# A gated delta-rule transformer block: the chunk solve on raw keys, token copies on two engines, roots on ScalarE

### What does this kernel compute?

```python
h = layernorm(x) * (1 + ca) + sa                 # rows sa, ca, ga, ... come from silu(c) @ wmod
# attention 1: 16 heads of 8, a recurrence over 512 tokens
q = l2norm(q); k = l2norm(k)                     # a / max(|a|, 1e-12), per head and token
alpha = sigmoid(h @ Wg.T + bg); beta = sigmoid(h @ Wb.T + bb)
S = a_t * (S - b_t * (S k_t) k_t^T) + b_t * v_t k_t^T
o = S q_t
x = x + ga * (outs @ Wout.T)
h = layernorm(x) * (1 + cb) + sb
# second block: rmsnorm, softmax attention, rmsnorm, a mixture of 8 experts (top 2) and a shared one
x = x + gb * ffn(h)
```

### What was edited?

The solve takes the keys as they leave the transposition (`k_raw`). The inverse square sum of the keys goes into the rows' factors (`bts`, `bgs`), the inverse norm into the values' factor (`btr`), and the queries' inverse norm into `dmq` and `gq`. The products of pairs of keys read one operand from PSUM bank 0, where the transposition left it; the summed query squares go to bank 7, and the sums of query and key products to bank 3. The decay diagonals go to banks 0 and 1 by ScalarE copies, not by matmuls. Six of the first output factors are added behind the last transfer term. The roots of both layer norms and of the RMS norm go from GpSimd's power to a ScalarE square root and a DVE reciprocal. The modulation matmuls precede the transposition of the normalised x. Two of four token copies go to DVE. The transpositions of the segment starts and the identity matmuls of `x_tok` go ahead of the carries. The matmuls that only keep PE running are fewer.

```diff
-    WARM_NORM = 4
-    DIAGONALS_AT = 5
     KK_NEAR = 2
-    WARM_KK = 2
-    FACTORS_AFTER = (0, 0, 1, 1, 2, 1, 1, 2)
+    FACTORS_AFTER = (0, 0, 0, 0, 0, 1, 1, 6)
...
+        WARM_NORM = ((None, 0, 2, T), (s_xf, 1, 1, T), (s_rms, NT, 2, P))
...
-            root(s_var, NT, mv[:, :, 1], 0, rstd[:, :], s_rstd)
...
-            pool.tensor_tensor(bdm[:, :, :, :], dm[:, :, :, :], gl[:, 1, :].rearrange("p (n i) -> p n i", i=C).unsqueeze(3).broadcast_to([P, N, C, C]), ALU.mult).then_inc(s_rhs, 1)
...
-            pool.wait_ge(s_kn, 1)
-            pool.tensor_tensor(wz[:, :, :, DH:R], kn[:, :, :].rearrange(n3, i=C),
-                               bgm[:, :, :].unsqueeze(3).broadcast_to([P, N, C, DH]), ALU.mult).then_inc(s_rhs, 1)
-            pool.tensor_tensor(kd[:, :, :, :], kn[:, :, :].rearrange(n3, i=C),
+            pool.wait_ge(s_kraw, 1)
+            pool.tensor_tensor(kd[:, :, :, :], k_raw[:, :, :].rearrange(n3, i=C),
                                dm[:, :, C - 1, :].unsqueeze(3).broadcast_to([P, N, C, DH]), ALU.mult).then_inc(s_kd, 1)
+            pool.wait_ge(s_kscaled, 1)
+            pool.tensor_tensor(bdm[:, :, :, :], dm[:, :, :, :], over_rows(bts[:, :]).broadcast_to([P, N, C, C]), ALU.mult).then_inc(s_rhs, 1)
+            pool.tensor_tensor(wz[:, :, :, DH:R], k_raw[:, :, :].rearrange(n3, i=C),
+                               bgs[:, :, :].unsqueeze(3).broadcast_to([P, N, C, DH]), ALU.mult).then_inc(s_rhs, 1)
             pool.wait_ge(s_qraw, 1)
-            pool.wait_ge(s_rnorm, 1)
-            link(pool.tensor_tensor(qn[:, :, :], q_raw[:, :, :], ss[:, 1, :].unsqueeze(1).broadcast_to([P, DH, L]), ALU.mult))
             for d in range(DH):
...
-            pool.tensor_tensor(qg[:, :, :, :], qn[:, :, :].rearrange(n3, i=C),
-                               gm[:, :, :].unsqueeze(3).broadcast_to([P, N, C, DH]), ALU.mult).then_inc(s_qg, 1)
+            pool.wait_ge(s_qscaled, 1)
+            link(pool.tensor_tensor(dmq[:, :, :, :], dm[:, :, :, :], over_rows(roots[:, 1, :]).broadcast_to([P, N, C, C]), ALU.mult))
+            pool.tensor_tensor(qg[:, :, :, :], q_raw[:, :, :].rearrange(n3, i=C),
+                               gq[:, :, :].unsqueeze(3).broadcast_to([P, N, C, DH]), ALU.mult).then_inc(s_qg, 1)
...
+            act.wait_ge(s_const, 1)
+            act.activation(pause[:, :], eps_wide[:, 0, 0:1], ACT.Sqrt)
+            act.wait_ge(s_var, NT)
+            act.activation(above[:, :], mv[:, :, 1], ACT.Sqrt, bias=eps_wide[:, 0, 0:1]).then_inc(s_std, 1)
...
-            for g in (0, 2):
+            for g in range(3):
                 act.wait_ge(s_proj, g + 1)
...
-            for i in range(2):
-                act.wait_ge(s_lanes, i + 1)
-                act.activation(sq[:, i].rearrange("p d t -> p (d t)"), bank(i), ACT.Square).then_inc(s_sq, 1)
-            act.wait_ge(s_ss, 1)
-            act.activation(ss[:, 0, :], ss[:, 0, :], ACT.Sqrt).then_inc(s_norm, 1)
+            act.wait_ge(s_lanes, 1)
+            act.activation(k_raw[:, :, :].rearrange("p d t -> p (d t)"), bank(0), ACT.Copy).then_inc(s_kraw, 1)
+            act.wait_ge(s_kraw, 1)
+            act.activation(sq[:, 0], k_raw[:, :, :], ACT.Square).then_inc(s_sq, 1)
+            act.wait_ge(s_lanes, 2)
+            act.activation(sq[:, 1].rearrange("p d t -> p (d t)"), bank(1), ACT.Square).then_inc(s_sq, 1)
             act.activation(q_raw[:, :, :].rearrange("p d t -> p (d t)"), bank(1), ACT.Copy).then_inc(s_qraw, 1)
-            act.wait_ge(s_kn, 1)
-            act.activation(bank(0), kn[:, :, :].rearrange("p d t -> p (d t)"), ACT.Copy).then_inc(s_knp, 1)
-            act.wait_ge(s_ss, 2)
-            act.activation(ss[:, 1, :], ss[:, 1, :], ACT.Sqrt).then_inc(s_norm, 1)
-            act.wait_ge(s_vz, 1)
             act.wait_ge(s_kd, 1)
             act.activation(kd_psum, kd[:, :, :, :], ACT.Copy).then_inc(s_kdp, 1)
+            act.wait_ge(s_inverse, 1)
+            act.activation(roots[:, 0, :], inverse[:, 0, :], ACT.Sqrt).then_inc(s_root, 1)
+            act.wait_ge(s_gdiag, 1)
+            act.wait_ge(s_kk, 2)
+            act.wait_ge(s_qraw, 1)
+            act.wait_ge(s_sq, 2)
+            for f in range(2):
+                act.activation(bank(f), gdiag[:, f * HALF:(f + 1) * HALF].rearrange("p n k r -> p (n k r)"), ACT.Copy).then_inc(s_gdp, 1)
+            act.wait_ge(s_inverse, 2)
+            act.activation(roots[:, 1, :], inverse[:, 1, :], ACT.Sqrt).then_inc(s_root, 1)
             act.wait_ge(s_ams, 1)
-            act.activation(am[:, :, :, :].rearrange("p n i j -> p (n i j)"), bank(4), ACT.Copy).then_inc(s_amc, 1)
...
+            for turn, g in enumerate((2, 3)):
                 act.wait_ge(s_t1, turn + 1)
...
+                act.activation(token_rows(g), token_bank(g), ACT.Copy).then_inc(s_tok_act, 1)
+            act.wait_ge(s_sxT, 1)
+            act.activation(sbd[:, 0:4].rearrange("p s c -> p (s c)"), bank(4), ACT.Copy).then_inc(s_sbd_act, 1)
...
+            act.wait_ge(s_var2, NT)
+            act.activation(deviation[:, 0, :], mv[:, :, 1], ACT.Sqrt, bias=eps_wide[:, 0, 0:1]).then_inc(s_rstd2, 1)
...
+            act.wait_ge(s_rms, NT)
+            act.activation(deviation[:, 1, :], sums[:, :], ACT.Sqrt, bias=eps_wide[:, 1, 0:1]).then_inc(s_rmss, 1)
...
+            guarded(rows[:, 0, :], tmp[:, 0:D])
             dve.sem_inc(s_gates, 1)
...
-            link(dve.scalar_tensor_tensor(bgm[:, :, :], gm[:, :, :], -1.0, bt, ALU.mult, ALU.mult))
             dve.sem_inc(s_decay, 1)
...
-            for g in (1, 3):
+            for g in (3,):
                 dve.wait_ge(s_proj, g + 1)
...
+            guarded(rows[:, 3, :], tmp[:, 0:D])
+            guarded(gb_col[:, :], gb_sign[:, :])
+            link(dve.tensor_scalar(rows[:, 2, :], rows[:, 2, :], 1.0, None, ALU.add))
+            dve.sem_inc(s_gates, 1)
+            k4 = k_raw[:, :, :].rearrange("p d (n i) -> p d n i", i=C)
+            def key_products(j):
+                link(dve.tensor_tensor(kkp[:, :, pairs_at[j]:pairs_at[j + 1]].rearrange("p d (n i) -> p d n i", n=N),
+                                       k4[:, :, :, j + 1:C], k_psum[:, :, :, j:j + 1].broadcast_to([P, DH, N, C - 1 - j]), ALU.mult))
+            def by_chunk(t):
+                return t.rearrange("p (n i) -> p n i", i=C)
+            dve.wait_ge(s_kraw, 1)
+            for j in range(KK_NEAR):
+                key_products(j)
+            dve.sem_inc(s_kk, 1)
             dve.wait_ge(s_sq, 1)
...
+            link(dve.reciprocal(inverse[:, 0, :], ss[:, 0, :]))
+            dve.sem_inc(s_inverse, 1)
+            link(dve.tensor_tensor(by_chunk(bts[:, :]), bt, by_chunk(inverse[:, 0, :]), ALU.mult))
+            link(dve.scalar_tensor_tensor(bgs[:, :, :], gm[:, :, :], -1.0, by_chunk(bts[:, :]), ALU.mult, ALU.mult))
+            dve.sem_inc(s_kscaled, 1)
+            for j in range(KK_NEAR, C - 1):
+                key_products(j)
+            dve.sem_inc(s_kk, 1)
+            dve.wait_ge(s_root, 1)
+            link(dve.tensor_tensor(by_chunk(btr[:, :]), bt, by_chunk(roots[:, 0, :]), ALU.mult))
             dve.wait_ge(s_lanes, 3)
             link(dve.tensor_tensor(wz[:, :, :, 0:DH], bank(3).rearrange("p (d n i) -> p n i d", d=DH, i=C),
-                                   bt.unsqueeze(3).broadcast_to([P, N, C, DH]), ALU.mult))
+                                   by_chunk(btr[:, :]).unsqueeze(3).broadcast_to([P, N, C, DH]), ALU.mult))
             dve.sem_inc(s_vz, 1)
-            dve.wait_ge(s_norm, 1)
-            link(dve.reciprocal(ss[:, 0, :], ss[:, 0, :]))
-            link(dve.tensor_tensor(kn[:, :, :], bank(0).rearrange("p (d t) -> p d t", d=DH), ss[:, 0, :].unsqueeze(1).broadcast_to([P, DH, L]), ALU.mult))
-            dve.sem_inc(s_kn, 1)
             dve.wait_ge(s_qss, 1)
-            link(dve.tensor_scalar(ss[:, 1, :], bank(2)[:, 0:L], L2_EPS * L2_EPS, None, ALU.max))
...
-            k4 = kn[:, :, :].rearrange("p d (n i) -> p d n i", i=C)
-            for j in range(C - 1):
-                m = C - 1 - j
-                if j == 1:
-                    dve.wait_ge(s_norm, 2)
-                    link(dve.reciprocal(ss[:, 1, :], ss[:, 1, :]))
-                    dve.sem_inc(s_rnorm, 1)
-                    dve.wait_ge(s_knp, 1)
-                one = (kn_psum if j else k4)[:, :, :, j:j + 1]
-                link(dve.tensor_tensor(kkp[:, :, pairs_at[j]:pairs_at[j + 1]].rearrange("p d (n i) -> p d n i", n=N),
-                                       k4[:, :, :, j + 1:C], one.broadcast_to([P, DH, N, m]), ALU.mult))
-                if j in (KK_NEAR - 1, C - 2):
-                    dve.sem_inc(s_kk, 1)
+            link(dve.tensor_scalar(ss[:, 1, :], q_sums, L2_EPS * L2_EPS, None, ALU.max))
...
+                    link(dve.reciprocal(inverse[:, 1, :], ss[:, 1, :]))
+                    dve.sem_inc(s_inverse, 1)
+                if j == 1:
+                    dve.wait_ge(s_root, 2)
+                    link(dve.tensor_tensor(gq[:, :, :], gm[:, :, :], by_chunk(roots[:, 1, :]), ALU.mult))
```

(115 more changed lines are left out.)

35 lines of the change are left out of this document (15 added, 20 removed).

### What does the profiler show before the change?

How to read it: one execution, slowest core, us unless ns; L and a number is a source line. 1 busy time by engine, 2 the same in 40 slices (tenths; PEclk the granted TensorE clock), 3 DMA queues, 4 the chain that set the end, 5 groups by cost and what they waited for, 6 DMA issues and landing times.

```text
span 224.3 us, 3720 instructions; the slowest of 8 cores (219.7 to 224.3 us)
## 1 busy us (share of the span) xinstructions
PE 201.4 (90%) x1303; PEld 132.2 (59%) x1303; DVE 155.3 (69%) x354; ACT 94.5 (42%) x181; POOL 114.1 (51%) x202
## 2 busy tenths in 40 slices
PE   7799799999999988598687999999885899999993
PEld 7653667444559877583422343433432699989992
DVE  4455578999459977315588989878798267873970
ACT  2053620010031104615545988777787754333320
POOL 1802059959949999104004776657556258450000
PEclk9857859999999999956999999999999999999999
DMA  5300000000000000020176271101110060003401
GB/s 120 95 0 0 3 1 0 0 1 0 3 0 0 0 0 3 0 94 1 57 201 97 77 230 47 49 10 42 47 38 13 8 182 3 0 3 81 108 3 45
DMA packets 10994, 9.32 MB, mean 42 GB/s; under 512 B 1328, under 2 KB 9408, under 8 KB 10976
## 3 DMA queue, kind: packets, MB, share of 16 engines
q1 hardware_dynamic: 10688, 8.69, 14.3%
q10 hardware_dynamic: 288, 0.39, 0.8%
HBM read 7.82 MB, written 1.26 MB: 41 GB/s over the span
## 4 chain that ended last, share of the span: by engine, by line
PE 61%; DVE 25%; ACT 5%; issue 5%; DMA 2%; POOL 1%; DVEq 0%; ACTq 0%; POOLq 0%
PE psum L1399 6%; PE psum L1582 5%; PE psum L1647 5%; PE psum L1542 5%; DVE sh L1071 4%; DVE sprod L1069 4%; PE psum L1348 3%; PE psum L1392 3%; PE psum L1611 3%; DVE negm L1149 3%; PE psum L1312 3%; PE psum L1613 3%; PE psum L1612 3%; PE psum L1567 2%; DVE tb L1028 2%
## 5 line engine op out<-in xcount | busy, mean ns | idle before, releaser
L1149 DVE TENSOR_REDUCE negm<-psum 128x1 f32<-128x512 f32 x64 | 41.3, 685 | 6.5 <-PE psum L1542 4.3
L862 ACT ACTIVATE ex<-psum 128x1024 f32<-128x1024 f32 x32 | 32.8, 1024 | 8.8 <-PE psum L1567 8.5
L1611 PE MATMUL psum<-h_hi,w_hi 128*128 128x256 f32 x72 | 25.8, 358 | 0.0
L1542 PE MATMUL psum<-ks,qs 64*128 64x512 bf16 x64 | 22.2, 384 | 0.8 <-DVE ks L1140 0.4
L1252 DVE TENSOR_TENSOR hid<-psum,ex 128x256 f32<-128x256 f32 x36 | 14.4, 420 | 11.4 <-ACT ex L900 11.0
L900 ACT ACTIVATE ex<-psum 128x256 f32<-128x256 f32 x36 | 13.4, 382 | 20.7 <-PE psum L1613 20.7
L1582 PE MATMUL psum<-ex,v_ext 128*32 128x256 f32 x256 | 20.4, 391 | 0.0
L1647 PE MATMUL psum<-hid,w_down 128*128 128x256 f32 x72 | 20.3, 380 | 0.0
L1613 PE MATMUL psum<-h_lo,w_hi 128*128 128x256 f32 x72 | 20.2, 280 | 0.0
L1612 PE MATMUL psum<-h_hi,w_lo 128*128 128x256 f32 x72 | 20.1, 280 | 0.0
L669 POOL TENSOR_TENSOR amp<-py,sh 128x1024 f32<-128x1024 f32 x7 | 17.6, 2548 | 3.2 <-ACT py L791 3.2
(11 more groups left out here) (259 smaller groups left out, 409.0 us busy)
## 6 DMA issues: line engine op xcount, KB each, us to landing
w_raw<-w_experts SPq DMA_DIRECT2D x9, 256.0 KB, 2.7
w_down<-w_experts SPq DMA_DIRECT2D x1, 1152.0 KB, 7.6
cb_first<-combine_rows SPq DMA_DIRECT2D x8, 128.0 KB, 3.2
ex<-combine_rows SPq DMA_DIRECT2D x8, 128.0 KB, 3.2
score_rows<-parts SPq DMA_DIRECT2D x2, 240.0 KB, 2.6
qs<-score_rows SPq DMA_DIRECT2D x2, 240.0 KB, 4.7
ks<-score_rows SPq DMA_DIRECT2D x2, 240.0 KB, 5.9
wmod_sb<-wmod ACTq DMA_DIRECT2D x1, 384.0 KB, 5.7
```

The costliest lines, as they stand in the source:

```text
L862: act.activation(ex[:, n % NX], psum[:, 3 + 2 * (n % 2):5 + 2 * (n % 2), :], ACT.Exp, scale=SCALE).then_inc(s_ex, 1)
L1149: dve.tensor_reduce(negm[:, w % 2, i // 2, i % 2:i % 2 + 1], ring_bank(u), AX, ALU.max, negate=True).then_inc(s_rel_dve, 1)
L1542: pe.matmul(dst, qs[head(g), p, tt * P:(tt + 1) * P], ks[head(g), p, :], start=True, stop=True, tile_position=(64 * g, 0)).then_inc(s_ring, 1)
L1611: pe.matmul(dst, w_hi[:, e, columns], rhs_hi, start=start, stop=False, skip_group_check=True)
```

### What were the times without the change?

| | before |
|---|---|
| time, median of 3 | 226.59 us (226.26 to 229.01) |
| the profiled execution: time, span | 226.01 us, 224.3 us |
| PE, DVE, POOL, ACT busy | 90%, 69%, 51%, 42% |
| layer norm to the last copy of the projections | 4.7 to 23.9 us |
| lanes to the first step of the solve | 24.1 to 36.9 us |
| solve, transfer terms | 36.9 to 63.2 us |
| chunk recurrence | 63.9 to 83.1 us |
| outputs to token order, output projection | 83.3 to 100.6 us |
| second norm, RMS norm, its transposition | 100.6 to 108.0 us |
| granted clock of PE: 11 to 18, 27 to 32, 34 to 94, 97 to 104 us | 0.50, 0.50, 1.00, 0.50 |

### What was expected?

The prediction took the span up to 108 us as a serial chain, so savings there should come off the end nearly whole. First stage 1.8, recurrence start 5 and RMS norm 0.9 sum to 7.7 us: 218.9 us, range 216.0 to 222.5.

### Did it help?

Change in run time: -2.6%.

The changed kernel takes 220.69 us (median of 4, 220.59 to 221.04), the kernel before 227.5 us beside it (226.26 to 229.01, median of 4). The ratio is 0.9735 with a 95% interval of [0.9685, 0.9784]: about 6.0 us less. Ratios leave out executions in which one die was disturbed or that took over 1.5% more than the fastest; medians take in all.

A forecast was written before the change was run, and what follows sets the result against it.

The forecast's parts named there:

- the sum 1.8 + 5 + 0.9 = 7.7 us: Whole chain: first stage and projections 1.8 us, recurrence start 5 us, RMS norm 0.9 us, giving 218.9 us.
- First stage, forecast 1.8 us: Start of kernel: shorter root (about 0.7 us) and modulation matmuls before normalised x start the wide matmul some 1.8 us earlier.
- the projections follow it: After the first stage: the projections start earlier by the same 1.8 us as the wide modulation matmul.
- The first solve step should come about 2.9 us earlier.: Solve: key products start on raw keys and read PSUM, so the step at 36.92 comes about 2.9 us earlier.
- The recurrence starts 5 us earlier: Solve's end: without diagonals (1.9 us) and with six factors moved behind, PE keeps up with DVE; recurrence 5 us earlier.
- the slack covers that: GpSimd's first product waits for the late factors; about 2 us of slack ahead of the last output sum covers it.
- Token copies, forecast "about nothing": Token copies and carries: about nothing, as DVE copies only after the segment start and `x_tok` matmuls precede the carries.
- RMS norm, forecast 0.9 us: RMS norm: 1.01 us of power leaves the chain, 0.9 us gained; the first of two roots hides behind centring.
- The strongest rival: Product sums, transfer terms: without keep-warm matmuls PE stays at 0.50 clock, taking back 5 us; 224 us; within 2%: chance 0.12.

### Why was the prediction right in direction, and where it missed?

The forecast was 218.9 us, faster, by the sum 1.8 + 5 + 0.9 = 7.7 us. Measured were 220.69 us, about 6.0 us less. The direction was right, but the sum holds terms that err both ways.

**The main cause of the gain**, by the point values, is the first stage: the root on ScalarE and the modulation matmuls ahead of the transposition of x. With it alone undone the changed kernel loses 4.2 of its 6.0 us (ratio 0.9922 [0.9837, 1.0008] to the kernel before, against 0.9735 [0.9685, 0.9784] with it). With it undone and six matmuls whose results nobody reads put into PE's idle time there, the ratio is 0.9747 [0.9674, 0.982]: a good part of its worth is that PE no longer idles ahead of the modulation matmuls, so that the granted clock doesn't fall to 0.50 in some core. How large that part is stays open: nearly all by these ratios, about half by the median core of the profiles (which ends at 220.7 us undone, 219.0 filled, 217.1 in the changed kernel). The second cause is the raw-key solve: with it taken out the ratio is 0.9873 [0.9831, 0.9916], so it carries 3.1 us; the intervals of these ratios are 1 to 2 us wide on either side, so 4.2 and 3.1 are not told apart. The parts need each other: the solve alone gives nothing that can be measured (0.9969 [0.992, 1.0017], 0.7 us), everything but the solve gives 2.9 us, and both together 6.0 us. One reason is at the lanes, below.

**First stage, forecast 1.8 us.** The size was right, with some luck. In the median core the wide modulation matmul starts 1.3 us earlier, the projections 1.7 us, and the lanes 2.2 us. But "the projections follow it" is not enough for the lanes: with the new first stage and the old solve they began at 19.0 us, with the old first stage and the new solve at 19.1 and 19.6 in two kernels, with both at 17.5, against 19.7 before. With the new first stage and the old solve it was DVE's own queue that held them; the solve part takes a copy and most of the guarding of modulation rows out of its way. What the forecast had no term for is the clock. The profile of the slowest core, which it read, has 0.50 from 11 to 18 us; the other seven cores had 1.00 there. The late core's lanes began at 24.1 us, the others' at 19.3 to 20.0. It was still 4.0 us behind the median core at q and k of the second block, and 2.5 us behind at the end, where the next slowest core was 0.7 us from it.

**"The first solve step should come about 2.9 us earlier."** It came 2.1 us earlier relative to the lanes (12.9 us down to 10.8). The mechanism held: the first key product of 448 elements took 1.67 us, and both of the first two now take 1.21 us. The old one began at 30.96 us, while GpSimd was at `kd`, a product of two SBUF operands, from 30.81 to 32.14 us, and ended at 32.63, 0.5 us behind it. The new ones read one operand from PSUM and run beside the same GpSimd product. The Trainium skill, in "SBUF — State Buffer", section "SBUF: two separate sides", says that a VectorE instruction with two SBUF inputs and a GpSimd instruction that reads SBUF take a shared port pair in turn, each for its whole length. The trace agrees with that for the old product: this is the row of `kd` in the slowest core before.

```profile
30.81 1.33 POOL L634 TENSOR_TENSOR kd<-kn,dm 128x512 f32<-128x512 f32 x1
```

**"The recurrence starts 5 us earlier", and "the slack covers that": the step that failed.** Of the 5 us, 2.9 belonged to the earlier solve step and about 2 to PE's backlog. The recurrence did start 1.9 us earlier after the solve step (27.0 us down to 25.2), so 4 us with the 2.1 us of that step. But the segment ends came only 0.6 us earlier after it (46.4 down to 45.8) and not 2. Two chains meet there. The matmuls that spread the segment ends need the end of the recurrence, and they stand in PE's queue behind the sum of GpSimd's sixth output product. PE in the slowest core before, and then in the slowest core of the changed kernel:

```profile
80.76 2.05 PE L1438 MATMUL psum<-amp,ident 128*128 128x128 f32 x16 [0.45 <-POOL amp L669]
83.27 1.80 PE L1449 MATMUL psum<-sh,rep 128*128 128x128 f32 x14 [0.46 <-DVEq L1072]
```

```profile
72.30 2.05 PE L1472 MATMUL psum<-amp,ident 128*128 128x128 f32 x16 [0.45 <-POOL amp L685]
74.19 1.73 PE L1483 MATMUL psum<-sh,rep 128*128 128x128 f32 x14
```

Before, PE had done that sum and stood idle for 0.46 us until DVE's recurrence ended: the recurrence was the limit, with GpSimd's chain close behind it. After, PE has no idle time there, and GpSimd's seven products of 2.55 us each are the limit. Their first waits for the first half of the output factors, 28.7 us after the solve step before and 28.8 us after. So the slack was about half a microsecond at the segment ends. The forecast had looked for it, "about 2 us", ahead of the last output sum, which PE does only behind the segment ends. Moving six factors behind the transfer terms moves the recurrence, but leaves the work that PE does ahead of GpSimd's start the same.

That the order matters all the same showed when it was put back in the changed kernel: 223.4 us, ratio 0.9897 [0.9831, 0.9964]. The recurrence is the limit again, and the segment ends come 0.9 us later in four cores. In the other four PE waits about 2 us for GpSimd's first factor product, the clock falls, and they come 2.6 us later.

**Token copies, forecast "about nothing".** In the time that is right: undone, the kernel takes 221.06 us, ratio 0.9758 [0.9681, 0.9834]. DVE's two copies take 1.01 us each, and the last token transposition comes 1.3 us later behind them; the new order behind it gives 1.1 us back (from there to the projection 6.7 us in one core, 7.8 with the old order, both at half clock). What the forecast had no term for is that a core can now keep the full clock in this stretch: it then takes 3.97 us. Four of eight cores did in the changed kernel, and none of the 24 cores of the three kernels with the old token part. As the slowest core was at half clock there all the same, the time gains nothing that can be measured.

**RMS norm, forecast 0.9 us.** From the projection to the second block's q and k the cores at half clock took 9.5 us before and 8.65 after, 0.9 us.

**What nobody had in the sum:** 2.0 us given back in the experts. PE waits 2.4 us for the combine weights in both kernels. Before, the clock fell behind that wait in one core of eight, after in all eight, and the stage took 46.8 us, not 44.8. With the wait filled by five matmuls it took 45.0 us, and the kernel 220.13 us, ratio 0.973 [0.9664, 0.9796], which is the changed kernel's within the noise: the stage's 1.8 us did not reach the time of the slowest core. In the six other kernels that were run, two to seven cores of eight had the fall. Why it varies so is not shown: the instructions around the wait are the same, in the changed kernel only about 7 us earlier.

**The strongest rival**, that PE stays at half clock through the product sums and transfer terms for want of keep-warm matmuls, did not come about. The clock was 0.50 from about 21 to 27 us in every core, but 1.00 from 30 us on through the solve and the recurrence.

### What carries over to other kernels?

Read the granted clock and the start of a stage in every core before taking the slowest core's profile as the kernel's. Where the slowest core sets the time, what some cores gain in a stage can stay invisible (3.97 us against 6.7 in the token part), and a core that is 4 us late early can be overtaken by others that lose their clock later. An idle gap of PE of one or two us ahead of PE-bound work can be worth filling even where the chain behind it isn't shortened: it was in the first stage (0.9922 down to 0.9747), and in the experts it was worth 1.8 us in the stage but nothing measurable in the time. And before crediting a stage that starts earlier, look for its parallel partner (here GpSimd's products), ask what starts that one, and measure the slack at the instruction where the two meet.

### What did the runs show of the hardware that was not expected?

- Nearly the same idle pattern of PE lets the clock fall in one core and not in another. In the kernel before PE stood for 0.83 and 0.64 us around 8 and 9 us in core 6 and the clock went to 0.50 from 10 to 18 us; with gaps of 1.15 and 0.64 us core 0 stayed at 1.00. The Trainium skill, in "TensorE: Matmul & The Clock Gate", Part 1, says that the monitor behind the clock runs free of the kernel's start, so that one kernel changes level at different places from run to run. The rows of the two cores agree with it; whether that is the cause was not tried.
- A GpSimd copy can hold up a small DVE instruction: the `tmp` row at 10.16 us took 1.08 us, as long as GpSimd's copy of 1.04 us beside it; the same instruction, of the same shape, took 0.21 us at 17.27 us.
- A copy of 64x512 from PSUM into the permuted token layout takes 1.01 us on DVE and about 1.01 on ScalarE; a copy with the same number of columns and no permutation took 0.60 us on ScalarE (`oT`, 128x512). That the permutation is the reason was not tried.
